# Softmax sums inverted through a DMA round trip for a dense output projection, and the diagonal cleared on GpSimd instead of masked on TensorE

## The chip, the core and the metric

The program runs on one core of one Trainium2 chip. Its time is the device time of that core in microseconds (us). Before the change the median of three runs is 1319.89 us (1318.75 to 1320.24).

The engines are named as the profile names them: PE is TensorE (PEld its weight loads), DVE VectorE, ACT ScalarE, POOL GpSimd, SP SyncE, which here issues all plain DMAs. Each engine works through its own list in order; they meet only at semaphores.

## The reference

For 8 batches of 512 tokens of width 256: layer norm, 16 heads of attention (width 16) over 512 context keys followed by the 512 own keys with a causal mask on the own part, an output projection with bias, a gated residual, a second layer norm, and one of eight expert feed-forward nets (width 1024) per token, chosen by the largest gate.

```python
dots = jnp.einsum('bhid,bhjd->bhij', q, k) * scale
mask = j_idx > i_idx + mem_len
dots = jnp.where(mask[None, None], -jnp.inf, dots)
attn = jax.nn.softmax(dots, axis=-1)
out = jnp.einsum('bhij,bhjd->bhid', attn, v)
out = out.transpose(0, 2, 1, 3).reshape(b, n, dim)
return out @ Wout + bout
...
x = x + jnp.tanh(g_xattn[0]) * _L0_xattn_ref(_layernorm(x), ctx_1024, Wq, Wkv, Wout, bout)
x = x + jnp.tanh(g_ffn[0]) * _L0_ffn_ref(_layernorm(x), w_red, wg, w1, b1, w2, b2)
```

## The kernel before, in words

The program has four stages: `setup` (constants), `project` (queries, keys and values of all batches, written to DRAM), `attend` (attention, output projection, second norm, gates and routing) and `experts` (40 tiles of 128 routed tokens). The change is in `attend`, with small consequences in `setup` and `project`.

`attend` goes through 8 batches b of 4 quads q (a quad is four heads), so 32 blocks; b = 0 and b = 7 are written out, b = 1 to 6 is a loop. A block has 16 steps u, four groups g of four heads. "(q, u)" below is step u of quad q; "(1, 10)" is quad 1, step 10.

* **Key scores** (`key_scores`, L1004): PE computes, keys on the partitions, the scores of one head into one of three PSUM banks `psS`; ACT takes the exponential (L943) into `wide`. Groups 0 and 1 are the context keys (two banks of 512 columns a step), groups 2 and 3 the own keys: group 2 two banks (512 and 384 columns), group 3 one bank of 256 + 128 columns. For own keys a 128 x 128 matmul (L1007) adds a mask of -1e30 above the diagonal to the diagonal block before ACT reads the bank.
* **Row maxima**: in the same step PE computes row scores of a later block (L985 to L987) into one of two banks `psA`, and DVE reduces them to a maximum (L683). The maxima come back, through a small transposition at u = 11 (`shift_rows`, L993, ACT copy L956 and a DMA of SP, L570), as extra rows of the next block's queries.
* **Values** (`values`, L1016): PE multiplies the exponentials of an earlier group with the values of the quad into `psO`; group 3 of a block is taken at u = 1 of the next block. Columns of ones beside the values make the softmax sums, which come out as further rows of `psO`.
* **Projection**: at u = 2 of the next block ACT copies `psO` to SBUF (L951). In the kernel before, a quad's copy stays spread out: 32 partitions to a head, of which 16 hold values and four the sums. POOL adds the four quads' tiles into `lsum` (`gather`, L630), which leaves each quad's sums in rows of their own, DVE takes reciprocals and copies them over the partitions (`sums`, L698 and L707, in eight pieces in quad 0 of the next batch), POOL multiplies (`divide`, L636), and PE projects each of four token tiles with four float32 matmuls of 128 rows (`project_out`, L1026), at (1, 2), (1, 4), (1, 6), (1, 8). The bias rides as one extra row.
* **The rest of a batch's tail** runs inside the next batch: DVE adds the residual (L732) and takes the norm's moments, POOL the inverse deviation (L623), ACT normalises (`normal`, L924, at (2, 2) and (2, 3)), PE transposes (L1034, (2, 6) and (2, 8)), reduces (L1042, (2, 10)), makes the logits (L1050, (2, 13)) and the ranks ((3, 5)), and POOL scatters the rows to DRAM (L642). The places are two tables, `TAIL_ROW` and `TAIL_COL` for PE, and `TAIL_DVE` for DVE.

SP's list in a block: 12 loads of the scores' operands for a later block (L119), one load of values (L125), in quads 0 and 1 half of an expert's second matrix (L594), and the DMA of the maxima (L570). After the last block, the last batch's tail runs by itself; there SP loads the experts' first matrices in four parts (L401), ACT and DVE or POOL split each into a high and a low bfloat16 part (L407, L413), and DVE's list has the first split ahead of the first residual.

Of the kernel before, what the change touches and what calls it, by code (L numbers as in the profile page):

```python
# [20 lines left out]
SN = DH // QUADS  # L21
# [107 lines left out]
def project(nc, c, ar, x, ctx, wq, wkv, parts_d, v_d):  # L129

    with ExitStack() as s:
# [46 lines left out]
        with nc.Block() as block:  # L178
# [39 lines left out]
            def _(pool):  # L218
# [9 lines left out]
                for p in range(2):  # L228
                    pool.memset(vs[p][:], 0.0).then_inc(ones_set, 1)
                    pool.wait_ge(ones_set, (1 + QUADS) * p + 1)  # L230
                    for q in range(QUADS):
                        pool.memset(vs[p][:, q, :, :, DH + SN * q:DH + SN * (q + 1)], 1.0).then_inc(ones_set, 1)
                        pool.wait_ge(ones_set, (1 + QUADS) * p + q + 2)
                    if p == 0:
                        rstd(0)
# [62 lines left out]
            def _(act):  # L298
# [21 lines left out]
                def body(i, p, last):  # L320
# [12 lines left out]
                    if isinstance(i, int) and i == 0:  # L333
                        act.wait_ge(ones_set, (1 + QUADS) * (p + 1))
# [81 lines left out]
def attend(nc, c, ar, x, w1, b1, w2, parts_d, v_d, rows_d):  # L416
# [7 lines left out]
    with ExitStack() as s:  # L424
# [12 lines left out]
        osb = sb("osb", [P, T], F32)  # L437
        lsum = sb("lsum", [P, T], F32)
        ot = [sb(f"ot{q}", [P, T], F32) for q in range(QUADS)]
# [32 lines left out]
        ge, gs = (a[0:1, 0:TILES * E].rearrange("p (t e) -> p t e", e=E) for a in (lsum, osb))  # L472
        b1n = osb[0:E * FC, 0:P]
# [15 lines left out]
        pv_done = sem("pv_done")  # L489
        shift_made, shift_in = sem("shift_made"), sem("shift_in")  # L490
        o_out, l_out, l_inv, r_out, ot_done = (sem(n) for n in ("o_out", "l_out", "l_inv", "r_out", "ot_done"))
        raw = [osb] + ot[1:]
# [29 lines left out]
        TAIL_ROW = {(1, 2): 0, (1, 4): 1, (1, 6): 2, (1, 8): 3, (2, 13): 7, (3, 5): 8}  # L522
        TAIL_COL = {(2, 6): 4, (2, 8): 5, (2, 10): 6}
# [37 lines left out]
        with nc.Block() as block:  # L561
            @block.sync
            def _(sp):
# [8 lines left out]

                sp.dma_start(b1n, b1.rearrange("e (c p) -> (e c) p", p=P)).then_inc(bias_in, 16)
# [4 lines left out]
                def body(b, first, last):  # L578
                    kind = (first, last)
                    for q in range(QUADS):  # L580
                        n = b * QUADS + q
                        bn, qn = (b, q + 3) if q == 0 else (b + 1, q - 1)
                        if q == 0 or not last:
# [3 lines left out]
                            load_v(sp, ar, v_d, bn, qn)  # L587
                        if q == 3:
# [14 lines left out]
                sp.wait_ge(row_out, 16 * NB * (B - 1))  # L603
                for w in range(4):
# [12 lines left out]
            def _(pool):  # L617
# [7 lines left out]
                def gather(b, q):  # L625

                    pool.wait_ge(o_out, QUADS * b + q + 1)
                    if q > 1:
# [890 lines left out]
```

## Time and profile before

| | us |
|---|---|
| median of three runs | 1319.89 |
| the profiled execution's own time | 1319.6 |
| its span, first to last instruction | 1317.9 |
| setup and project, to about | 201 |
| attend, to its last block's end, about | 1017.8 |
| tail of the last batch, to the experts' first row load | 1074.7 |
| experts, to the end of the span | 1317.9 |

Over the span PE is busy 1184.6 us (90%), DVE 872.5 (66%), ACT 718.7 (55%) and POOL 296.7 (23%); the mean granted clock of PE is 0.956 of full speed. The shares are means over stages with different limits, so a term of time has to be read in its stage. A batch inside the loop takes 100.0 us. Matmuls are pipelined: what one costs is read from its start to the start of the next, not from its duration.

### The profile page before, as it was taken

To read this page: it belongs to the slowest core of one execution; us is meant where nothing else is said; L and a number is where in the kernel's file an instruction comes from. 1 tells how busy PE (TensorE), PEld (TensorE's weight loads), DVE (VectorE), ACT (ScalarE), POOL (GpSimd) and SP (SyncE) were. 2 spreads that over 40 slices of the span, in tenths; PEclk is the share of its full clock that TensorE was granted. 3 is DMA by queue.
4 is the path that set the end of the run, shared out by engine and by line. 5 is a ranking of instruction groups with operands and counts; after the bars stand their busy time and mean duration, and the time that the engine had idled before them with its cause. 6 is when DMAs were issued, how large, how long until landed. Compare 5 with 4: busy or idle time off the path is not lost. (4 is left out here: it accounts for less than half of the span.)

```text
span 1317.9 us, 29188 instructions
## 1 busy us (share of the span) xinstructions
PE 1184.6 (90%) x9266; PEld 677.4 (51%) x9267; DVE 872.5 (66%) x1493; ACT 718.7 (55%) x1585; POOL 296.7 (23%) x275
## 2 busy tenths in 40 slices
PE   3998987999999999999999999999998429999997
PEld 1655552443544544444534444444442318999997
DVE  7443327778768768768768867867861636666765
ACT  1554550767567567566566566666666514444443
POOL 5433330001202202202202202202202421111111
PEclk9999995999999999999999999999999659999999
DMA  3599951747438437437536635634401646666663
GB/s 128 218 296 261 353 233 53 129 68 125 70 62 142 73 54 123 98 54 120 101 53 109 113 53 105 117 53 96 76 2 57 232 157 229 237 227 230 224 232 112
DMA packets 85381, 180.36 MB, mean 137 GB/s; under 512 B 11534, under 2 KB 52177, under 8 KB 79058
## 3 DMA queue, kind: packets, MB, share of 16 engines
q1 hardware_dynamic: 81874, 171.24, 52.2%
q0 software_dynamic: 3456, 8.46, 1.8%
q8 instruction: 29, 0.48, 0.1%
q14 instruction: 22, 0.18, 0.1%
HBM read 91.36 MB, written 46.35 MB: 104 GB/s over the span
## 5 line engine op out<-in xcount | busy, mean ns | idle before, releaser
L683 DVE TENSOR_REDUCE nm<-psA 128x1 f32<-128x640 f32 (+3 forms) x512 | 510.8, 1017 | 156.5 <-PE psA L987 153.6
L943 ACT ACTIVATE wide<-psS 128x512 f32<-128x512 f32 (+1 forms) x896 | 451.3, 573 | 245.2 <-PE psS L1007 126.4
L1004 PE MATMUL psS<-W 104*128 104x512 bf16 (+3 forms) x1024 | 298.7, 347 | 25.0 <-ACT wide L943 23.8
L1016 PE MATMUL psO<-wide,W 128*32 128x512 f32 (+3 forms) x2048 | 229.3, 532 | 0.0
L1004 PEld LDWEIGHTS psS<-W 104*128 104x128 bf16 x1024 | 92.4, 98 | 241.3 <-ACT wide L943 183.3
L985 PE MATMUL psA<-W 96*128 96x512 bf16 x512 | 201.8, 394 | 12.2 <-PEq L178 7.5
L986 PE MATMUL psA<-W 96*128 96x128 bf16 (+3 forms) x512 | 157.3, 307 | 0.0
L1344 ACT ACTIVATE g<-fH,b1T 128x128 f32<-128x128 f32 x320 | 91.5, 369 | 117.7 <-PE fH L1433 112.3
L1433 PE MATMUL fH<-hh,wide 128*128 128x128 bf16 x1920 | 122.1, 221 | 5.0 <-DVE hh L1370 5.0
L1433 PEld LDWEIGHTS fH<-hh,wide 128*128 128x128 bf16 x1920 | 115.2, 99 | 7.4 <-issue 5.7
L987 PE MATMUL psA<-mask_q,identb 128*128 128x128 bf16 x512 | 115.1, 225 | 0.0
L1444 PE MATMUL fY<-W,gh 128*128 x640 | 111.3, 273 | 0.4
L1007 PE MATMUL psS<-mask_k,identb 128*128 128x128 bf16 x512 | 99.2, 220 | 0.0
L278 DVE SCALAR_TENSOR_TENSOR rest<-psQ,part 128x512 f32<-128x512 f32 x48 | 32.0, 682 | 88.8 <-ACT part L311 82.6
L1444 PE MATMUL fY<-W,gl 128*128 x320 | 87.2, 273 | 0.0
L1324 POOL DMA_INDIRECT out_dram<-res,ids x40 | 39.5, 988 | 204.1 <-DVE res L1394 202.4
L987 PEld LDWEIGHTS psA<-mask_q,identb 128*128 128x128 bf16 x512 | 50.7, 99 | 66.5 <-issue 8.5
L630 POOL TENSOR_TENSOR lsum<-lsum,ot 128x512 f32<-128x512 f32 x16 | 20.2, 1265 | 285.6 <-ACT ot L951 278.9
L242 POOL TENSOR_TENSOR part<-rest,part 128x512 bf16<-128x512 f32 x48 | 55.9, 1168 | 100.9 <-ACT part L318 100.3
L1026 PE MATMUL psA<-wout,ot 128*128 128x256 f32 x256 | 64.8, 400 | 15.1 <-POOL ot L636 11.5
L985 PEld LDWEIGHTS psA<-W 96*128 96x128 bf16 x512 | 50.4, 98 | 45.7 <-DVE nm L683 13.9
L1016 PEld LDWEIGHTS psO<-wide,W 128*32 128x32 f32 x2048 | 43.8, 108 | 50.1 <-issue 32.0
(167 smaller groups left out, 1384.2 us busy)
## 6 DMA issues: line engine op xcount, KB each, us to landing
wide<-W SPq DMA_DIRECT2D x40, 1024.0 KB
W<-qk_parts SPq DMA_DIRECT2D x192, 128.0 KB, 5.2
qk_parts<-part SPq DMA_DIRECT2D x16, 1152.0 KB, 5.4
v_quads<-vs SPq DMA_DIRECT2D x8, 2048.0 KB, 7.6
W<-v_quads SPq DMA_DIRECT2D x32, 512.0 KB, 6.9
W<-qk_parts SPq DMA_DIRECT2D x192, 64.0 KB, 4.6
stage<-in_L_ffn_w_dram SPq DMA_DIRECT2D x16, 512.0 KB, 7.6
wide<-in_L_ffn_w_dram SPq DMA_DIRECT2D x4, 2048.0 KB, 7.8
```

The costliest lines, as they stand in the source:

```text
L683: dve.tensor_reduce(nm[q % 2][:, i, h:h + 1], ps[:, 0:TM + (i + 1) * P], AX.X, ALU.max, negate=True).then_inc(row_read, 1)
L943: act.activation(pr[g % 2][:, h, 512 * k:512 * k + width(bank)], psS[cols_r.bank(kind, "exp", q, u, k)][:, 0:width(bank)], ACT.Exp).then_i ...
L985: pe.matmul(ps[:, 0:TM], mine, ks[q][0:SROWS, h, 0:TM], start=True, stop=True)
L986: pe.matmul(ps[:, TM:nk], mine, ks[q][0:SROWS, h, TM:nk], start=True, stop=False)
L987: pe.matmul(ps[:, nk - P:nk], c["identb"][:], c["mask_q"][:], start=False, stop=True).then_inc(row_done, 1)
L1004: ins = pe.matmul(ps[:, at:at + nq], ks[q][0:SROWS + MROWS, h, kb * P:(kb + 1) * P], qs[q][0:SROWS + MROWS, h, q0:T], start=True, stop=not ...
L1007: ins = pe.matmul(ps[:, at:at + P], c["identb"][:], c["mask_k"][:], start=False, stop=True)
L1016: ins = pe.matmul(psO[32 * h:32 * h + 32, q0:T], vq[q][:, kb, h, :], pr[g % 2][:, h, at:at + T - q0], start=kb == 0, stop=kb == KB - 1)
L1026: ins = pe.matmul(ps[:, 0:D], ot[q][:, n * P:(n + 1) * P], c["wout"][:, q, :], start=q == 0, stop=q == QUADS - 1)
L1344: ins = act.activation(g[r % 2][:, f, :], psH[2 * (r % 2) + j][:, k, :], ACT.Gelu, bias=b1T[:, bass.ds(e * FC + f, 1)])
L1433: ins = pe.matmul(psH[2 * p + j][:, k, :], own[p][:, kc, a, f * P:(f + 1) * P], hh[p][:, kc, b, :], start=n == 1, stop=n == 3 * KC)
L1444: ins = pe.matmul(psY[p][:, 0:D], (gl if b else gh)[p][:, f, :], W2[:, bass.ds(at + (f * 2 + a) * D, D)], start=f == 0 and m == 0, stop=f ...
```

## The change

Two things are changed together.

**Projection.** ACT still copies `psO`, into one of two tiles `raw`. SP then packs it by DMA: per quad four DMAs of 16 rows into `pk` (two dense tiles of 128 rows for all heads) and four of one row each, the sums, into DRAM (`repack`). Once per batch SP reads the sums back as 128 x 64 (`collect`), DVE inverts them in one instruction (`inverse_sums`, at (0, 12)), SP writes them to DRAM and reads them back with 16 DMAs, each spreading a row over 16 partitions (`spread`). POOL adds the bias to the residual's input, and multiplies two tiles instead of four. PE projects with two matmuls per token tile instead of four. POOL's gathers and DVE's eight pieces go. The places of the tail move later by half a block or more.

**Mask.** The 16 mask matmuls of each block (L1007) go. Instead POOL zeroes the exponentials above the diagonal in SBUF after ACT has written them: `clear`, four `affine_select` of 128 x (4 heads x 128) float32 per block, two after step 11 and two after step 15. `values` of groups 2 and 3 waits for them.

```diff
-        TAIL_ROW = {(1, 2): 0, (1, 4): 1, (1, 6): 2, (1, 8): 3, (2, 13): 7, (3, 5): 8}
-        TAIL_COL = {(2, 6): 4, (2, 8): 5, (2, 10): 6}
+        TAIL_ROW = {(1, 10): 0, (1, 12): 1, (1, 14): 2, (2, 0): 3, (3, 4): 7, (3, 12): 8}
+        TAIL_COL = {(2, 12): 4, (2, 14): 5, (3, 1): 6}
...
+                def repack(n, q):
+                    sp.wait_ge(o_out, n + 1)
+                    for h in range(HQ):
+                        o, r = 64 * (q % 2) + DH * h, raw[q % 2]
+                        sp.dma_start(pk[q // 2][o:o + DH, :], r[32 * h:32 * h + DH, :]).then_inc(pk_in[q % 2], 16)
+                        sp.dma_start(sums_d[HQ * q + h:HQ * q + h + 1, :], r[32 * h + DH:32 * h + DH + 1, :]).then_inc(pk_in[q % 2], 16)
+
+                def collect(tb):
+                    for p in range(2):
+                        sp.wait_ge(pk_in[p], 2 * PK * (tb + 1))
+                    sp.dma_start(lc[:], sums_d.rearrange("h (c n) -> (h c) n", c=CH)).then_inc(l_in, 16)
+
+                def spread(tb):
+                    sp.wait_ge(l_inv, tb + 1)
+                    sp.dma_start(inv_d.rearrange("h (c n) -> (h c) n", c=CH), li[:]).then_inc(l_st, 16)
+                    sp.wait_ge(l_st, 16 * (tb + 1))
+                    for k in range(KC):
+                        for h in range(P // DH):
+                            o = P // DH * k + h
+                            sp.dma_start(hT[DH * h:DH * (h + 1), k, :], inv_d[o:o + 1, :].to_broadcast([DH, T])).then_inc(r_in, 16)
...
                             load_v(sp, ar, v_d, bn, qn)
+                        if q == 1 and not first:
+                            sp.wait_ge(ot_done, KC * b)
+                        if not (first and q == 0):
+                            repack(n - 1, (q - 1) % QUADS)
+                        if q == 0 and not first:
+                            collect(b - 1)
...
                             send_shift((q + 1) % QUADS, cols_r.count(b, kind, "shift", q))
+                        if q == 0 and not first:
+                            spread(b - 1)
...
                 sp.wait_ge(row_out, 16 * NB * (B - 1))
+                repack(B * QUADS - 1, QUADS - 1)
+                collect(B - 1)
+                spread(B - 1)
                 for w in range(4):
...
-                    for q in range(QUADS):
-                        pool.wait_ge(r_out, QUADS * tb + q + 1)
-                        pool.tensor_tensor(ot[q][:], raw[q][:], hT[:, q % 2, :], ALU.mult).then_inc(ot_done, 1)
+                    pool.wait_ge(x_in, 16 * (tb + 1))
+                    pool.tensor_tensor(xres[:], xres[:], c["boutb"][:].unsqueeze(1).to_broadcast([P, NB, D]), ALU.add).then_inc(xb_done, 1)
+                    pool.wait_ge(r_in, 16 * (P // DH) * KC * (tb + 1))
+                    for k in range(KC):
+                        pool.tensor_tensor(ot[k][:], pk[k][:], hT[:, k, :], ALU.mult).then_inc(ot_done, 1)
...
+                def clear(b, kind, q, g):
+
+                    for k, at in enumerate((0, 512) if g == 2 else (0, 2 * P)):
+                        diagonal = pr[g % 2][:, :, at:at + P]
+                        pool.wait_ge(col_read, cols_r.count(b, kind, "exp", q, 4 * g + 3, k if g == 2 else 0))
+                        pool.sem_inc(passed_pool, 1)
+                        pool.affine_select(out=diagonal, in_=diagonal, compare_op=ALU.is_ge, fill=0.0, base=0,
+                                           pattern=[[0, HQ], [1, P]], channel_multiplier=-1).then_inc(cleared, 1)
...
                 def body(b, first, last):
+                    kind = (first, last)
                     for q in range(QUADS):
...
+                        if q in (1, 3):
+                            split_w2(b, q // 2)
+                        if q == 2 and not first:
+                            rstd(b - 1)
+                        clear(b, kind, q, 2)
+                        clear(b, kind, q, 3)
                         if q == 0 and not first:
-                            gather(b - 1, QUADS - 1)
                             divide(b - 1)
...
+                        if q == 3 and not first:
+                            scatter(b - 1)
+                            pool.wait_ge(row_out, 16 * NB * b)
...
+                def inverse_sums(tb):
+
+                    dve.wait_ge(l_in, 16 * (tb + 1))
+                    dve.reciprocal(li[:], lc[:]).then_inc(l_inv, 1)
...
-                    if (q, u) in ((2, 2), (2, 3)):
-                        normal(b - 1, u - 2)
+                    if (q, u) in ((2, 9), (2, 10)):
+                        normal(b - 1, u - 9)
...
                         ins = pe.matmul(ps[:, at:at + nq], ks[q][0:SROWS + MROWS, h, kb * P:(kb + 1) * P],
-                                        qs[q][0:SROWS + MROWS, h, q0:T], start=True, stop=not causal)
-                        if causal:
-                            ins = pe.matmul(ps[:, at:at + P], c["identb"][:], c["mask_k"][:], start=False, stop=True)
+                                        qs[q][0:SROWS + MROWS, h, q0:T], start=True, stop=True)
...
                     pe.wait_ge(col_read, exped)
+                    if g >= 2:
+                        pe.wait_ge(cleared, 4 * n + 2 * (g - 2) + parts[-1] + 1)
...
-                    for q in range(QUADS):
-                        ins = pe.matmul(ps[:, 0:D], ot[q][:, n * P:(n + 1) * P], c["wout"][:, q, :], start=q == 0, stop=q == QUADS - 1)
+                    for k in range(KC):
+                        ins = pe.matmul(ps[:, 0:D], ot[k][:, n * P:(n + 1) * P], c["wout"][:, k, :], start=k == 0, stop=k == KC - 1)
```

In `project`, POOL sets each of the two value tiles `vs` to one with a single memset in place of a memset to zero and four strided ones; in `setup`, the output weights come in one DMA and are no longer cleared first.

Where instructions stand now. First PE at the end of a block's group 3, before; `psS` are key scores, `psA` row scores, `psO` values:

```order
L1016 MATMUL psO<-wide,W 32x512 x4
L1004 MATMUL psS<-W 128x256
L1007 MATMUL psS<-mask_k,identb 128x128
L1004 MATMUL psS<-W 128x128
L1007 MATMUL psS<-mask_k,identb 128x128
L985 MATMUL psA<-W 128x512
L986 MATMUL psA<-W 128x384
L987 MATMUL psA<-mask_q,identb 128x128
```

and the same place after:

```order
L1035 MATMUL psO<-wide,W 32x512 x4
L1023 MATMUL psS<-W 128x256
L1023 MATMUL psS<-W 128x128
L1005 MATMUL psA<-W 128x512
L1006 MATMUL psA<-W 128x384
L1007 MATMUL psA<-mask_q,identb 128x128
```

The two matmuls of `mask_k` have gone (L1007 of the new numbering is the row scores' own mask, which stays).

Then POOL in the loop's quads 0 and 1, before; `lsum` and `ot` belong to the projection, `stage` to the expert's second matrix:

```order
L630 TENSOR_TENSOR lsum<-lsum,ot 128x512
L635 REGISTER_ALU
L636 TENSOR_TENSOR ot<-osb,hT 128x512
L635 REGISTER_ALU
L636 TENSOR_TENSOR ot<-ot,hT 128x512
L635 REGISTER_ALU
L636 TENSOR_TENSOR ot<-ot,hT 128x512 x2
L657 ISA
L659 ISA
L659 COPY W<-stage 128x4x256
```

and after, where `wide` holds the exponentials:

```order
L678 AFFINE_SELECT wide<-wide 128x4x128
L676 REGISTER_ALU
L678 AFFINE_SELECT wide<-wide 128x4x128
L676 REGISTER_ALU
L678 AFFINE_SELECT wide<-wide 128x4x128 x2
L659 REGISTER_ALU
L660 TENSOR_TENSOR xres<-xres,boutb 128x1024
L661 REGISTER_ALU
L663 TENSOR_TENSOR ot<-pk,hT 128x512 x2
L685 ISA
L687 ISA
L687 COPY W<-stage 128x4x256
```

The multiplication now stands behind all four selects of quad 0, and the split of the second matrix and quad 1's selects stand behind the multiplication.

Last SP behind the last block, before:

```order
L565 DMA xres<-in_x_dram 128x4x256
L401 DMA wide<-in_L_ffn_w_dram 128x4x1024 x4
L611 TENSOR_LOAD padi
L611 ISA x2
L612 ISA
```

and after:

```order
L577 DMA pk<-raw 16x512
L578 DMA sums<-raw 1x512
L583 DMA lc<-sums 128x64
L587 DMA inv_sums<-li 128x64
L592 DMA hT<-inv_sums 16x512 x16
L398 DMA wide<-in_L_ffn_w_dram 128x4x1024 x4
```

The loads of the experts' first matrices (L401, now L398) stand behind the packing of the last quad (the last of its four pairs is shown) and the whole round trip of its sums.

## Rows read from the trace of the kernel before

**Rows 1.** Stretches, quads 0, 1, 2 of a batch: length, busy PE, PEld, DVE, ACT, POOL, clock.

```profile
319.96:341.82 21.86, 21.28 (x165) 9.26 (x164) 21.02 (x31) 14.77 (x31) 8.54 (x7) 1.00 0.62 106
341.82:370.49 28.67, 28.12 (x198) 14.96 (x197) 20.06 (x35) 15.24 (x31) 2.20 (x3) 1.00 0.46 80
370.49:398.09 27.60, 25.02 (x186) 11.28 (x185) 17.24 (x26) 18.54 (x39) 1.26 (x1) 1.00 0.43 65
```

**Rows 2.** Timeline, PE, a mask matmul in group 3: start, duration, line, idle in brackets.

```profile
433.53 0.22 PE L1007 MATMUL psS<-mask_k,identb 128*128 128x128 bf16 x1
433.59 0.22 PE L1004 MATMUL psS<-W 104*128 104x128 bf16 x1
```

**Rows 3.** Timeline, PE, one token tile of the projection and what follows it.

```profile
341.34 1.94 PE L1026 MATMUL psA<-wout,ot 128*128 128x256 f32 x8
343.12 0.60 PE L1004 MATMUL psS<-W 104*128 104x512 bf16 x2
```

**Rows 4.** Timeline, ACT: half of the normalisation in quad 2's first steps.

```profile
371.01 1.10 ACT L924 ACTIVATE xres<-row 128x256 f32<-128x256 f32 x2
```

**Rows 5.** Timeline, ACT: a block's last exponential.

```profile
436.40 0.49 ACT L943 ACTIVATE wide<-psS 128x384 f32<-128x384 f32 x1 [0.23 <-PE psS L1007]
```

**Rows 6.** Timeline, PE: first score behind step 10; the values of that last exponential.

```profile
430.51 0.38 PE L1004 MATMUL psS<-W 104*128 104x512 bf16 x1
...
439.70 0.64 PE L1016 MATMUL psO<-wide,W 128*32 128x256 f32 x8
```

**Rows 7.** Groups by shape: select, strided memset, multiplication, reciprocal: busy us, mean ns, idle.

```profile
L1181 POOL TENSOR_SCALAR_AFFINE_SELECT ident<-ident 128x128 f32<-128x128 f32 x1 | 0.3, 292 | 0.2 <-POOL mhalf L1178 0.2
...
L232 POOL MEMSET vs<- 128x128 f32 x8 | 5.9, 738 | 0.5
...
L636 POOL TENSOR_TENSOR ot<-osb,hT 128x512 f32<-128x512 f32 x8 | 10.1, 1268 | 78.2 <-DVE hT L707 78.2
...
L698 DVE RECIPROCAL lsum<-lsum 128x128 f32<-128x128 f32 x32 | 29.7, 937 | 14.5 <-POOL lsum L630 14.5
```

**Rows 8.** Timeline, SP's queue in a quad 0: the last loads, then the maxima.

```profile
421.77 0.41 SPq L594 DMA_DIRECT2D stage<-in_L_ffn_w_dram  x1
433.59 0.76 SPq L570 DMA_DIRECT2D W<-mT  x1
```

**Rows 9.** Two lines of SP's DMAs: issue duration in ns, min/median/max.

```profile
L119 SPq DMA_DIRECT2D W<-qk_parts x384: 324/375/1908, 69.0 to 925.9; - x192
...
L570 SPq DMA_DIRECT2D W<-mT x32: 711/746/922, 224.5 to 994.4; - x32
```

**Rows 10.** DMA issues: KB each, median us from issue to landing.

```profile
sorted_rows<-pad SPq DMA_DIRECT2D x9, 130.0 KB, 1.8
```

**Rows 11.** Timeline, POOL: the scatter of the last batch but one, first and last.

```profile
1006.88 1.11 POOL L642 DMA_INDIRECT sorted_rows<-row,slots  x1 [0.17 <-issue]
...
1010.83 0.96 POOL L642 DMA_INDIRECT sorted_rows<-row,slots  x1 [0.30 <-issue]
```

**Rows 12.** Timeline, all engines, behind the last block.

```profile
1015.96 0.87 ACT L943 ACTIVATE wide<-psS 128x384 f32<-128x384 f32 x2 [0.80 <-PE psS L1007]
...
1017.80 25.57 SPq L401 DMA_DIRECT2D wide<-in_L_ffn_w_dram  x4
...
1029.43 4.43 DVE L413 TENSOR_TENSOR W<-wide,W 128x4096 bf16<-128x4096 f32 x1 [1.83 <-ACT W L407]
...
1033.77 0.42 DVE L732 TENSOR_TENSOR row<-psA,xres 128x256 f32<-128x256 f32 x1
```

**Rows 13.** Timeline, DVE: copies in `project` beside POOL's memsets, and without.

```profile
8.74 7.91 DVE L287 COPY W<-sel 8x4096 bf16<-8x4096 bf16 x2 [0.30 <-PEq L1154]
...
24.77 2.29 DVE L287 COPY W<-sel 8x4096 bf16<-8x4096 bf16 x1
```

**Rows 14.** Timeline, POOL and DVE: two operations on SBUF at once.

```profile
401.42 2.14 POOL L662 TENSOR_TENSOR W<-stage,W 128x1024 f32 x1 [0.27 <-POOL W L659]
...
402.24 1.36 DVE L804 TENSOR_TENSOR pick<-cumr,oh 128x32 f32<-128x32 f32 x1
```

More of the change, by code:

```diff
@@ L436, in attend @@
         mT = [sb(f"mT{p}", [MROWS, T], BF16) for p in range(2)]
[L437 to L439 removed]
+        raw = [sb(f"raw{p}", [P, T], F32) for p in range(2)]
+        pk = [sb(f"pk{k}", [P, T], F32) for k in range(KC)]
+        ot = [sb(f"ot{k}", [P, T], F32) for k in range(KC)]
+        lc = sb("lc", [P, T // CH], F32)
+        li = sb("li", [P, T // CH], F32)
         xres = sb("xres", [P, NB, D], F32)
@@ L663, in body @@
-                        if q == 1 and not first:
-                            rstd(b - 1)
-                        if not first:
-                            if q == 3:
-                                scatter(b - 1)
-                                pool.wait_ge(row_out, 16 * NB * b)
+                        if q == 3 and not first:
+                            scatter(b - 1)
+                            pool.wait_ge(row_out, 16 * NB * b)
                 iterate(pool, body)
-                gather(B - 1, QUADS - 1)
@@ L840, in body @@
                                 maxima(rows_r.count(b, kind, "max", q, u), psA[rows_r.bank(kind, "max", q, u)], q + a[0], a[1], a[2])
-                            if q == 0 and u in SUMS and not first:
-                                sums(b - 1, SUMS[u])
+                            if (q, u) == (0, 12) and not first:
+                                inverse_sums(b - 1)
                             if not first:
@@ L890, in _ @@
                 iterate(dve, body)
-                for part in range(8):
-                    sums(B - 1, part)
+                inverse_sums(B - 1)
                 parts = tail(B - 1, B - 1, END, "end")
@@ L946, in body @@
                                     act.wait_ge(pv_done, 4 * n)
-                                    if q == 1 and not first:
-                                        act.wait_ge(ot_done, QUADS * b)
-                                    if q >= 2 and not first:
-                                        act.wait_ge(row_done, rows_r.count(b, kind, "tail", 3))
-                                    act.activation(raw[(q - 1) % QUADS][:], psO[:], ACT.Copy).then_inc(o_out, 1)
+                                    if q == 3 or not first:
+                                        act.wait_ge(pk_in[(q - 1) % 2], PK * (2 * b + (1 if q == 3 else 0 if q > 0 else -1)))
+                                    act.activation(raw[(q - 1) % 2][:], psO[:], ACT.Copy).then_inc(o_out, 1)
                                 if u == SHIFT_AT and not (last and q == QUADS - 1):
@@ L1125, in _ @@
                 iterate(pe, body)
-                values(cols_r.count(B - 1, END, "exp", QUADS - 1, 15, 0), QUADS - 1, 3)
+                values(B * QUADS - 1, cols_r.count(B - 1, END, "exp", QUADS - 1, 15, 0), QUADS - 1, 3)
                 for j in range(9):
@@ L1151, in setup @@
         sel_set = sem("sel_set")
-        load, wload, cleared, built, ints_set, tanh_done, step, norm_done, scaled, tr = (
-            sem(n) for n in ("g_load", "w_load", "cleared", "built", "ints_set", "tanh_done", "step", "wg_norm", "scaled", "wg_tr"))
+        load, wload, built, ints_set, tanh_done, step, norm_done, scaled, tr = (
+            sem(n) for n in ("g_load", "w_load", "built", "ints_set", "tanh_done", "step", "wg_norm", "scaled", "wg_tr"))
         with nc.Block() as block:
```

115 lines of the change are left out of this document (42 added, 73 removed).

## The prediction

> **What bounds the kernel now.** I read the busy time by stretch first, the stretches being the blocks of one batch. A block of quad 0 takes 21.86 us, and PE is busy 21.28 of it; quad 1, which holds the old projection, takes 28.67 with 28.12 busy [rows 1]. Quad 0 carries all of DVE's work on the sums (21.02 busy), and yet it is no longer than a block needs, so DVE and ACT have room and PE sets the pace of a block. Only quad 2 differs: 27.60 us with 25.02 busy; PE stands idle 2.6 us there, 2.0 more than in quad 0, while ACT, with the normalisation in its first steps [rows 4], is busiest. So inside the batches I count PE's issue time, from the start of a matmul to the start of the next. Behind the last block it is otherwise: the timeline there shows one chain, SP's load of the experts' matrices, ACT's split, DVE's split, and only then the first residual on DVE [rows 12]. There I count latencies.
>
> The profiled execution took 1319.6 us, 1.7 more than its span and 0.3 less than the median; the sum is made on it.
>
> **Masks taken off PE.** From a mask matmul's start to the next instruction's are 0.06 us (433.53 to 433.59 [rows 2]), though its row says 0.22. A block loses 16: 0.93 us at 0.058. In 32 blocks that is 29.7 us. All 16 stand in groups 2 and 3. Bounds: nothing, if another engine takes up the time, and 29.7 plus the little that ACT gains by getting its banks earlier. I take off a tenth, 3 us, for waits that may come up behind: PE has one more semaphore to wait for at three places of a block, and DVE's small tail operations now lie in groups 2 and 3 of quad 3. That tenth is chosen, not worked out. Term: -26.7.
>
> **The selects.** A select has 512 elements a partition in four runs of 128. No row shows it; one run of 128 took 0.29 us [rows 7], so four take between 0.29 and 1.17, if run lengths cost nothing more. POOL does pay for short runs: a strided memset of 128 elements in runs of four took 0.74, four times which is 2.95, the far upper end [rows 7]. I take 0.6, near the row of the same operation. Cover: a block's last exponential ends at 436.89 [rows 5], and the values that need it start at 439.70 [rows 6], 439.5 without the masks between. Two selects and a gap of 0.3 (POOL's, as between two splits [rows 14]) end at 436.9 + 0.1 + 0.6 + 0.3 + 0.6 = 438.5, so 1.0 us is left and the selects are free. At 1.17 each they end at 439.6, 0.1 late. The pair after step 11 has a longer cover, two steps and the values between. On POOL nothing is queued ahead of them that waits long, but for the multiplication in quad 0, below.
>
> **Projection on PE.** A token tile of eight records took 1.78 us (341.34 to 343.12 [rows 3]), and half of the records go. Quad 1 was 6.81 us longer than quad 0 [rows 1], and half of that is 3.4 us per batch. Seven of the eight batches are projected inside the loop: -23.8. Bounds 0 to 7 x 4 x 0.89 = 24.9. The eighth counts in the tail.
>
> **Quad 2.** The normalisation (two pieces of 1.10 us on ACT [rows 4]) moves from steps 2 and 3, where ACT writes two full banks a step, to steps 9 and 10. Of the 2.0 us of extra idle PE time some should go, but the transpositions now stand in PE's tightest group. I take 0.4 a batch, -3 us; bounds 0 and -14.
>
> **The round trip inside the loop.** In quad 0 SP is through its loads at 421.8 [rows 8]. A DMA's issue takes 0.38 us as the median of the operand loads and 0.75 for the maxima's broadcast [rows 9]; I take 0.45 with the gap, near the first, and keep 0.8 as the other end. Eight packing DMAs end at 425.4, land at 427.2 (1.8 us [rows 10]), and the collected sums are there at 429.5. DVE takes them at step 12, about where SP now sends the maxima, 433.6 less 0.6 of masks [rows 8]; its reduction ends near 433.9, and a reciprocal of 64 elements is half of 0.94 [rows 7]: 434.4. So DVE doesn't wait. Store and landing, 436.3; 16 issues, 443.5; landing, 445.3; two multiplications of 1.27 [rows 7], 447.9. PE wants them at (1, 10). In quad 0 the place behind step 10 is reached at 430.51 [rows 6], 430.2 without six masks, and in quad 1 one block later, 21.86 [rows 1] less 0.93: 451.1. That leaves 3.2 us: 0. Queued behind the 16 issues on SP are quad 1's 13 loads, which nobody needs in this block, a packing that waits for the product, half of the expert's matrix, and the maxima's DMA, which the next block's scores wait for. At 0.45 each they are through at 443.5 + 5.9 + 3.6 + 0.5 = 453.5, about when PE and ACT have the maxima ready behind step 11, with four steps of the block to come: 0 as well. POOL's split of the expert's matrix and quad 1's selects stand behind the multiplication, and have until step 13.
>
> **Start.** POOL's memsets slowed DVE's first copies: 7.91 us for two, 2.29 for one without them [rows 13]. With one short memset instead of five operations the second copy is free of it: -2, bounds 0 and -3.
>
> **Tail of the last batch.** Here the change costs. Before, SP issued the first load (L401) at 1017.80 [rows 12]. Now it comes behind this chain: last exponential, 1016.83; two selects, 1018.4; POOL's scatter of the batch before, which now stands behind them, four instructions and 4.9 us [rows 11], 1023.4; landing, 1025.2, for which SP waits before it packs; eight issues, 1028.8; landing, 1030.6; collecting, 1032.5; reciprocal, 1033.1; store, 1035; 16 issues, 1042.2. The load is 24.4 us late; with semaphores I take 25. Everything behind hangs on it: the load's time, ACT's split, DVE's split from 1029.43, and the first residual at 1033.77 as that ends [rows 12]. The halved projection is hidden there. Bounds: 22 with 0.35 a DMA, 33 with 0.8.
>
> **Sum.** 1319.6 - 26.7 - 23.8 - 3 - 2 + 25 = 1289.1. Faster by 30.
>
> **Rivals.**
> *The round trip is late in the loop.* With 0.8 a DMA the 16 issues end at 449.1 and the product comes at 453.5, 2.4 us after PE wants it; the row of the maxima's DMA (0.75, from SBUF and with a broadcast) speaks for it, the 384 rows of operand loads at 0.38 against [rows 9]. 7 x 2.4 = 17 and 8 more in the tail: 1314. It decides from 0.65 a DMA on.
> *The masks' time comes back.* PE's gain in groups 2 and 3 runs into the two banks that DVE empties, with the tail's small operations on top in quad 3. For it: DVE was busy 21.02 of quad 0's 21.86; against: that block was no longer for it [rows 1]. With half of the gain lost: 1303.
> *POOL and DVE shut each other out.* A DVE operation with two inputs in SBUF, `pick`, took 1.36 us and ended at 403.60, 0.04 after POOL's subtraction [rows 14]: it stood still beside POOL. If each of quad 3's four selects holds DVE for 0.6 us on PE's path, that is 2.4 x 7 = 17 us: 1306. Against: the maxima, which are DVE's bulk, read PSUM. The Trainium skill has this as a rule (SBUF — State Buffer, "SBUF: two separate sides"): the pair of ports that the two engines share is locked for a whole instruction, the loser waits in full. By that rule, the trace agrees.
> *Slower: the selects gate PE.* If a select takes t, values wait 2t + 0.4 - 2.6 us in each of 32 blocks from t = 1.1 on. From t = 1.6 all 30 us are gone (1.0 x 32), and at the strided memset's 2.95 it is 3.7 x 32 = 118 us: 1407. For it: the 0.74 of the short runs; against: runs here are 128 long [rows 7].
>
> **How the numbers follow.** The forecast has 0.60, with its own range of 1278 to 1300; the round trip late 0.10; masks' time back 0.13; the lock 0.04; slower by the selects 0.08; still more gained, under 1278 (quad 2 in full, a short tail), 0.05. The range 1278 to 1313 leaves out about 0.2. The measurement tells about 0.2%, 2.6 us, from no change. Of the late round trip I give 0.06 to faster, 0.03 to same and 0.01 to slower, since its price could fall on either side of 1314; the selects' case is slower, the rest faster: faster 0.88, same 0.03, slower 0.09.
>
> **What would show it.** A block of quad 0 or 3 at 20.9 to 21.1 us, quad 1 near 24.4, quad 2 near 26.3; selects near 0.6 us; values not idle for POOL; PE at (1, 10) not idle for POOL's product; the first load behind the last block 24 to 26 us after the last exponential, from 1.0 before. It is wrong if the selects take over 1.1 us, if SP's spreading DMAs are over 0.65 us apart, or if a block stays over 21.5 us.

## The result and the profile after

The changed kernel takes 1277.32 us (median of 4 runs, 1276.06 to 1280.01) against 1319.87 before: ratio 0.9682, 95% interval 0.9665 to 0.9699. It is faster by 42.6 us where 30 were forecast, and 0.7 us below the low end of the range. The profiled execution took 1277.94 us, 1.7 more than its span.

First the quads of one batch, 0 to 3, as the busy time by stretch shows them (columns as in [rows 1], which shows quads 0 to 2 of before; there a quad 3 takes 21.86 us):

```profile
593.42:614.19 20.77, 20.37 (x150) 8.33 (x149) 16.67 (x20) 14.66 (x31) 6.29 (x7) 1.00 0.55 128
614.19:638.83 24.64, 24.14 (x166) 11.04 (x165) 18.70 (x26) 14.99 (x32) 8.06 (x8) 1.00 0.79 137
638.83:662.33 23.50, 23.10 (x162) 9.57 (x161) 17.81 (x28) 18.05 (x39) 6.84 (x8) 1.00 0.55 84
662.33:684.96 22.63, 21.70 (x166) 9.44 (x164) 17.94 (x37) 14.83 (x33) 4.93 (x7) 1.00 0.53 97
```

Quad 0 lost 1.1 us and DVE's sums (21.02 busy before, 16.67 now). Quad 1 lost 4.0. In quad 2 PE stood idle 2.58 us before, 0.40 now. Quad 3, which took over the small operations, is 0.8 longer. A batch is 91.5 us in place of 100.0.

The blocks of the first batch carry no projection and no tail, so they price the masks alone. One of them before, and the same one after:

```profile
276.50:298.29 21.79, 21.38 (x166) 8.87 (x165) 16.28 (x19) 14.86 (x32) 1.27 (x1) 1.00 0.54 83
```

```profile
273.64:294.70 21.06, 20.61 (x150) 7.90 (x149) 16.27 (x19) 14.79 (x32) 5.56 (x6) 1.00 0.61 92
```

16 matmuls fewer on PE, 0.73 us less. The selects as a group (duration in ns, min/median/max; first and last start), and who waited for them:

```profile
L678 POOL TENSOR_SCALAR_AFFINE_SELECT wide<-wide x128: 625/634/646, 243.2 to 952.8; 128x512 f32<-128x512 f32 x128
...
  PE psO L1035: 1.6, 1
```

PE waited once, behind the very last block. There the timelines of ACT, POOL, SP and DVE show the chain that answers to [rows 12]:

```profile
951.19 0.87 ACT L964 ACTIVATE wide<-psS 128x384 f32<-128x384 f32 x2 [0.76 <-PE psS L1023]
...
952.22 1.22 POOL L678 TENSOR_SCALAR_AFFINE_SELECT wide<-wide 128x512 f32<-128x512 f32 x2 [2.17 <-ACT wide L964]
...
957.57 0.96 POOL L669 DMA_INDIRECT sorted_rows<-row,slots  x1 [0.30 <-issue]
...
960.19 0.51 SPq L577 DMA_DIRECT2D pk<-raw  x1
...
968.91 7.27 SPq L592 DMA_DIRECT2D hT<-inv_sums  x16
976.22 16.26 SPq L398 DMA_DIRECT2D wide<-in_L_ffn_w_dram  x3
...
987.66 4.42 DVE L410 TENSOR_TENSOR W<-wide,W 128x4096 bf16<-128x4096 f32 x1 [20.26 <-ACT W L404]
992.01 0.75 DVE L755 TENSOR_TENSOR row<-psA,xres 128x256 f32<-128x256 f32 x2
```

The last exponential ends at 952.06. The first load is issued 24.2 us later, and the first residual starts 39.9 us after that exponential, where it was 16.9 before. From it to the experts' first rows it is 40.7 us (40.9 before), and from there to the end 243.5 (243.2): behind the residual nothing changed.

### The profile page after: what moved, and what is told of

Same layout as the page of the kernel before. It is cut to its first block and busy times, and to the rows that moved or that the text cites. A ratio compares the mean times of both kernels' runs of the same rounds, so it can differ in the third digit from the quotient of the medians.

```text
span 1276.2 us, 28538 instructions
## 1 busy us (share of the span) xinstructions
PE 1126.8 (88%) x8626; PEld 620.4 (49%) x8627; DVE 829.7 (65%) x1405; ACT 711.7 (56%) x1585; POOL 336.6 (26%) x361
## 5 line engine op out<-in xcount | busy, mean ns | idle before, releaser
L964 ACT ACTIVATE wide<-psS 128x512 f32<-128x512 f32 (+1 forms) x896 | 445.8, 575 | 191.7 <-PE psS L1023 189.7
L1023 PE MATMUL psS<-W 104*128 104x512 bf16 (+3 forms) x1024 | 288.8, 346 | 15.8 <-ACT wide L964 14.3
L678 POOL TENSOR_SCALAR_AFFINE_SELECT wide<-wide 128x512 f32<-128x512 f32 x128 | 78.3, 635 | 456.8 <-ACT wide L964 456.8
L1023 PEld LDWEIGHTS psS<-W 104*128 104x128 bf16 x1024 | 79.8, 98 | 229.9 <-ACT wide L964 185.0
L1007 PE MATMUL psA<-mask_q,identb 128*128 128x128 bf16 x512 | 115.3, 225 | 0.0
L1007 PEld LDWEIGHTS psA<-mask_q,identb 128*128 128x128 bf16 x512 | 50.7, 99 | 66.4 <-issue 8.3
L1045 PE MATMUL psA<-wout,ot 128*128 128x256 f32 x128 | 37.7, 425 | 34.3 <-POOL ot L663 25.7
L1455 PEld LDWEIGHTS fY<-W,gh 128*128 128x128 bf16 x640 | 62.4, 97 | 10.1 <-issue 1.6
```

Of the source, the lines that this page charges most:

```text
L678: pool.affine_select(out=diagonal, in_=diagonal, compare_op=ALU.is_ge, fill=0.0, base=0, pattern=[[0, HQ], [1, P]], channel_multiplier=-1) ...
L964: act.activation(pr[g % 2][:, h, 512 * k:512 * k + width(bank)], psS[cols_r.bank(kind, "exp", q, u, k)][:, 0:width(bank)], ACT.Exp).then_i ...
L1007: pe.matmul(ps[:, nk - P:nk], c["identb"][:], c["mask_q"][:], start=False, stop=True).then_inc(row_done, 1)
L1023: ins = pe.matmul(ps[:, at:at + nq], ks[q][0:SROWS + MROWS, h, kb * P:(kb + 1) * P], qs[q][0:SROWS + MROWS, h, q0:T], start=True, stop=True)
L1455: ins = pe.matmul(psY[p][:, 0:D], (gl if b else gh)[p][:, f, :], W2[:, bass.ds(at + (f * 2 + a) * D, D)], start=f == 0 and m == 0, stop=f ...
```

## The experiments

Block lengths below are read between ACT's copies of `psO`, one a block.

**e1: the late places, on the kernel before.**

```
- TAIL_ROW = {..., (2, 13): 7, (3, 5): 8};  TAIL_COL = {(2, 6): 4, (2, 8): 5, (2, 10): 6}
+ TAIL_ROW = {..., (3, 4): 7, (3, 12): 8};  TAIL_COL = {(2, 12): 4, (2, 14): 5, (3, 1): 6}
- if (q, u) in ((2, 2), (2, 3)): normal(b - 1, u - 2)
+ if (q, u) in ((2, 9), (2, 10)): normal(b - 1, u - 9)
  (gates at (3, 7); DVE's operations from the logits on at (3, 4) to (3, 14))
```

> The kernel before, with only the later places of the batch's tail: normalisation at steps 9 and 10 of quad 2 in place of 2 and 3, transpositions, reduction, logits and ranks as far behind it as in the changed kernel, and DVE's small operations with them. The old projection, its places, the mask matmuls and DVE's sums stay. Theory: the term 'Quad 2' was too small; quads 2 and 3 together shrink from 49.5 us to 47.6 to 48.0 (1.5 to 1.8 a batch), the whole to 1307 to 1310 us. Rival, the prediction's size: 0.4 a batch, 1317 us. Rival, the extra gain of the changed kernel came from another part (the sums taken off DVE, the halved projection): no change, 1320 us.

Measured: 1359.61 us, ratio 1.0311 (1.0293 to 1.0328). The term itself came out as the theory had it: quads 2 and 3 took 24.29 and 23.30, together 47.59 where before has 49.46, 1.87 less a batch. Quad 2 of this run, in the columns of the first table:

```profile
693.95:718.24 24.29, 23.89 (x178) 10.44 (x177) 16.61 (x19) 18.15 (x39) 1.27 (x1) 1.00 0.56 81
```

PE idles 0.40 us in it. But quad 0 grew from 21.9 us to between 29.6 and 31.7, which no theory had. Timelines of POOL and DVE at its start, and under them one line of its waits (waiting, releaser: total us, times, longest):

```profile
527.74 0.96 POOL L642 DMA_INDIRECT sorted_rows<-row,slots  x1 [0.30 <-issue]
536.00 1.26 POOL L630 TENSOR_TENSOR lsum<-lsum,ot 128x512 f32<-128x512 f32 x1 [7.30 <-DMA sorted_rows<-row,slots]
...
537.29 0.95 DVE L698 RECIPROCAL lsum<-lsum 128x128 f32<-128x128 f32 x1 [7.52 <-POOL lsum L630]
...
PEld psA L985 <- DVE nm L683: 7.5, 2, 7.1
```

Later ranks mean a later scatter; POOL waits for its landing before it gathers the sums, DVE's reciprocal waits for the gathering, the maxima stand behind it, and PE behind the maxima. In these blocks the granted clock, too, is 0.84 to 0.89.

**e5: the same places, packed so that the scatter is early.** Ranks behind step 8 of quad 3, DVE's last operation at step 10.

> The kernel before with normalisation at steps 9 and 10 of quad 2, transpositions behind steps 12 and 14, and what follows packed as tightly as possible, so that the ranks end at step 10 of quad 3 (step 14 in the run before, step 7 in the kernel before). Theory: the places save 1.9 us a batch in quads 2 and 3 together (49.5 to 47.6), and quad 0 stays at 21.9 since POOL's scatter has landed before the sums of the last quad are gathered: 7 x 1.9 = 13, 1306 us. Rival: the scatter still lands after quad 0's start, the gather waits for it, DVE's reciprocal waits for that and the maxima stand behind it: quad 0 at 24 to 27 us, 1320 to 1340 us. Rival: it is the small operations, not the normalisation, whose place counts, and packing them loses the gain: quads 2 and 3 over 48.5, 1313 us or more.

Measured: 1303.28 us, ratio 0.9888 (0.9867 to 0.9909). Quad 0 is 21.91 again, which confirms the chain. Quad 2 is 24.27; quad 3 is 23.88, so packing costs 0.6 there and 1.31 a batch is left. The sum of the blocks fell by 16.4 us: six batches at 1.31, 3.8 in the last, and 4.7 because three of before's quad 2 ran at a granted clock of 0.94 (29.1 to 29.2 us), and none here. (0.94 is a mean: part of such a block runs at the lower of TensorE's two levels, 1.2 in place of 2.4 GHz.)

Normalisation and transpositions moved together in both runs, but the trace of before tells them apart. Timelines of ACT and PE there, at the start of the quad 2 of [rows 1]:

```profile
371.01 1.10 ACT L924 ACTIVATE xres<-row 128x256 f32<-128x256 f32 x2
371.99 1.09 ACT L943 ACTIVATE wide<-psS 128x512 f32<-128x512 f32 x2
...
372.64 0.39 PE L1004 MATMUL psS<-W 104*128 104x512 bf16 x1 [1.33 <-ACT wide L943]
...
372.94 1.11 ACT L924 ACTIVATE xres<-row 128x256 f32<-128x256 f32 x2
...
374.59 0.39 PE L1004 MATMUL psS<-W 104*128 104x512 bf16 x1 [1.01 <-ACT wide L943]
```

ACT does half of the normalisation and only then the exponential that frees PE's bank, twice; these two waits are 2.34 of the quad's 2.58 us of idle PE time. In e1's quad 2 PE waits for an exponential once, 0.4 us. So it is the normalisation's place that counts.

**e2: the masks off, on the kernel before.** Line 1007, the mask matmul, goes; nothing stands in its place.

> The kernel before without its mask matmuls on key scores and with nothing in their place: the causal mask of the second pass is left out. Theory, from the plain blocks of the changed kernel: 0.73 us a block, 32 x 0.73 = 23.4, so 1296.5 us. Rival, the full price of the prediction, 16 x 0.058 = 0.93 a block: 1290 us. Rival, the masks are worth more beside DVE's sums or in the tight quad 2 (over 1.2 a block there): under 1287 us.

Measured: 1303.07 us, ratio 0.9878 (0.9862 to 0.9895), 16.4 less. Plain blocks and quad 3 lost 0.73 to 0.78 (21.06 and 21.07), quad 1 0.91, as the theory has it or a little more; but quad 0 stayed at 21.9. There DVE, with its sums, is busy 21.06 of 21.90 us. That is 5 of the 7 us that are missing from the theory's 23.4; besides, five quads 2 ran at a granted clock of 0.94 here, where before has three. The theory missed DVE's limit, and so did the prediction.

**e3: the masks back, on the changed kernel.** Mask matmuls as before, selects and PE's wait for them out.

> The changed kernel with the mask matmuls back and without the selects: the projection of half the records and the new places alone. Theory: plain blocks at 21.8 us again, 32 x 0.73 = 23.4 more plus the 2 to 3 us that the last selects and the scatter behind them cost in the tail, taken off: 1298 us. Rival, full price of 0.93 a block: 1305 us. Rival, the masks were nearly free and the selects cost as much: within 5 us of the changed kernel, 1277 to 1282 us.

Measured: 1299.43 us, ratio 0.9848 (0.9831 to 0.9865), 22.1 over the changed kernel. Quads 21.55, 25.28 to 25.99, 24.29, 23.29; plain blocks 21.79. So taking the sums off DVE is worth 0.36 in quad 0, and quads 2 and 3 are e1's to 0.01. Quad 1 has two lengths. Where it has the longer one, the timelines of DVE and POOL show:

```profile
632.48 2.05 DVE L725 TENSOR_TENSOR mp<-nm,mp 128x16 bf16<-128x16 f32 x1
...
632.36 2.13 POOL L690 TENSOR_TENSOR W<-stage,W 128x1024 f32 x1 [0.27 <-POOL W L687]
```

DVE's subtraction of 16 elements, 0.17 us elsewhere, took 2.05 and ended 0.04 us after POOL's.

**e12: POOL's split moved away from it.**

```
+ if q == 1: pool.wait_ge(col_read, cols_r.count(b, kind, "exp", q, 11, 0))
  split_w2(b, q // 2)
```

> The run with the masks back, with POOL's split of the expert's matrix in quad 1 held until the exponential of step 11. In that run quad 1 took 25.28 us in the first steady batch and 25.94 to 25.99 in those after, and in those DVE's subtraction of 16 elements on the maxima took 2.0 us in place of 0.17 and ended 0.04 us after POOL's subtraction. Theory: POOL's operation holds a path to SBUF that DVE's needs for its two inputs; with the split away from it the subtraction takes 0.17 in every quad 1 and the quad 25.3: 0.66 x 6 = 4 less, 1295 to 1296 us, and the projection's own share of quad 1 is 28.67 - 25.28 = 3.4 us a batch. Rival: DVE's subtraction waits for something else, and quad 1 stays at 25.9: 1299 us.

Measured: 1296.68 us (1292.08 to 1299.88), ratio 0.9833 (0.9803 to 0.9864). The total is too scattered to tell 4 us, but in the trace the subtraction takes 0.17 and quad 1 25.28 or 25.29 in all six steady batches. The theory holds. The projection's own share is 28.67 - 25.28 = 3.4 us a batch.

**e4: no selects, no masks.**

> The changed kernel without the selects and without PE's wait for them: the causal mask of the second pass is left out. Theory: the selects are hidden in every block but the last; blocks within 0.1 us of the changed kernel's, and only the tail is 2 to 3 us shorter: 1274 to 1276 us. Rival, the selects hold values back or slow DVE beside them: 0.2 us a block or more, 1268 us or less. Rival, PE's three waits cost by themselves some 0.05 us each: 0.15 x 32 = 5, 1270 us.

Measured: 1276.33 us, ratio 0.9668 (0.9652 to 0.9684). Every steady quad is the changed kernel's to 0.01 us, and the first load comes 22.1 us after the last exponential in place of 24.2. The selects, and PE's waits for them, are free inside the loop.

**e6: every select three times.**

> The changed kernel with every select done three times, one behind the other. In the changed kernel the pair behind a block's last exponential ends 1.4 us after it and the values that need it start 2.2 us later. Theory: three times each is 6 x 0.62 and some 0.3 of semaphores, 4.0 us, so values start 0.4 to 0.5 us late in 32 blocks, 13 to 16 us, and the tail is 2.6 longer: 1293 to 1296 us. Rival, the prediction's margin (1.0 us left beside two selects of 0.6 and a gap): values 1.6 us late, 51 us: 1330 us. Rival, POOL's longer hold of a shared path slows DVE's operations too: DVE's maxima longer than 0.8 to 1.2 us, over 1310 us.

Measured: 1384.48 us, ratio 1.049 (1.0472 to 1.0509), far over the theory. In a plain block, timelines of POOL and PE, the changed kernel first and then this run:

```profile
290.15 1.22 POOL L678 TENSOR_SCALAR_AFFINE_SELECT wide<-wide 128x512 f32<-128x512 f32 x2 [3.60 <-ACT wide L964]
...
292.44 0.86 PE L1035 MATMUL psO<-wide,W 128*32 128x256 f32 x16
```

```profile
303.68 0.63 POOL L683 TENSOR_SCALAR_AFFINE_SELECT wide<-wide 128x512 f32<-128x512 f32 x1 [0.16 <-POOL wide L679]
...
304.46 1.23 PE L1040 MATMUL psO<-wide,W 128*32 128x256 f32 x16 [2.19 <-POOL wide L683]
```

In the changed kernel the pair ends at 291.37 and values start at 292.44: 1.07 us to spare, as the prediction had it (1.0), not the 2.2 of this expectation, which was read at quad 0 alone. A chained select takes 0.80 with its semaphore, and values came 2.2 us late. The block grew by more than that:

```profile
282.15:307.30 25.15, 22.75 (x150) 8.74 (x149) 16.20 (x18) 14.99 (x31) 10.32 (x14) 0.91 0.53 79
```

It is 4.1 us longer than the same block of the changed kernel above: PE idles 2.0 more, and, with the same 150 matmuls at a granted clock of 0.91 in place of 1.00, is busy 2.1 more.

**e9: SP's wait for the scatter moved behind the loads.**

> The changed kernel with one line moved: behind the last block SP waits for the scatter of the batch before only at its padding, not before it packs. Theory: packing starts 4 us earlier (956.1 in place of 960.2 us), the first load and all that hangs on it too: 1273 us, and the first load comes 20 us after the last exponential in place of 24. Rival: POOL, which stands in the same scatter and then prepares the residual input, is what the chain waits for: within 1.5 us of the changed kernel.

Measured: 1271.73 us, ratio 0.9645 (0.9628 to 0.9661). First load 19.3 us after the last exponential, first residual 35.0. The wait for the scatter was on the chain and cost 4.9.

**e7 and e10: the first load between packing and collecting**, with 2 spreading DMAs (e7) or the 16 (e10); no wait for the scatter in either.

> The changed kernel with another tail of the last batch: SP doesn't wait for the scatter before it packs, issues the first load of the experts' matrices between packing and collecting, and spreads the inverse sums with 2 DMAs in place of 16 (in the loop as well). Theory: the load starts 16 us earlier and stops being what the first residual waits for; that then waits for the product, which is 5 us earlier by the wait for the scatter and 5.5 by the spreading: first residual 10 to 16 us earlier, 1262 to 1268 us. Rival: the load's traffic holds up the collecting and spreading DMAs behind it on the same queue by its own 6 to 8 us: 1268 to 1275 us. Rival: the tail hangs on something else, ACT's and DVE's splits: 1275 us or more.

> As the run with the load behind the packing, but with the 16 spreading DMAs of the changed kernel in place of 2. Theory: two DMAs land 6 us after their issue, so that in the loop POOL's product comes too late for the projection (quad 1 at 25.5 in place of 24.6 us in most batches); with 16 the loop is that of the changed kernel, 5 us less, and the tail loses 1 to 3 us at the spreading: 1265 to 1267 us. Rival: quad 1's 0.9 us came from elsewhere: 1270 to 1272 us.

Measured: e7 1269.30 us, ratio 0.9614 (0.9595 to 0.9633); e10 1270.53, 0.963 (0.9614 to 0.9647). The load holds up the collecting DMA, as the rival said: in e7 the sums are there at 968.1, 6.8 us after its issue. In the loop e10 had the expected 24.64 in quad 1, but for another reason than the one given. SP's and POOL's timelines in e7's loop:

```profile
424.03 1.31 SPq L590 DMA_DIRECT2D hT<-inv_sums  x2
...
432.40 2.50 POOL L663 TENSOR_TENSOR ot<-pk,hT 128x512 f32<-128x512 f32 x2 [4.58 <-DMA hT<-inv_sums]
```

Counted from the start of the block (ACT's copy, here at 428.75), the product starts at 3.65 us; in the changed kernel's steady batches it starts at 4.00 to 4.14. So it comes earlier, not later, and just that made quad 1 longer, 25.5 in most batches, by e3's collision again. POOL's split follows the product. In the five long quad 1s of e7 it begins at 7.23 to 7.41, ahead of DVE's cast (7.27) or subtraction (7.48), and one of these takes 2.0 to 2.1 us beside it. In the one steady batch in which the product came at 3.99, the split began at 7.74, behind both, and quad 1 took 24.63, as in every steady batch of e10. The two DMAs land 7.1 us after the second is issued, the sixteen 1.8 us (the median of the DMA view) after theirs, so fewer issues gain little. In the profiled executions e10's loop is 4.2 us shorter than e7's, and its tail up to the experts' first rows 1.9 longer.

**e8: both first loads ahead of packing.**

> As the run with the load behind the packing, but both first loads of the experts' matrices are issued before packing. Theory: splits are all out of the way when the residuals come, but two loads, some 12 to 16 us of traffic, stand ahead of the packing's data: 1265 to 1272 us, not better than the load behind the packing. Rival: small DMAs pass the loads (other engines of the 16 are free): 1258 to 1263 us.

Measured: 1270.84 us, ratio 0.9627 (0.9606 to 0.9647): as the theory says, no better. Five of its six steady quad 1s are long by the same collision.

**e11: a tail put together from these.**

```
  sp: repack; collect; store of the inverse sums; load 0; 16 spreading DMAs; loads 1 to 3
- pool: low_w1(1)                 + dve: low_w1(1) with low_w1(2), ahead of the logits
- act: high_w1(3); copy 6; gates  + act: copy 6; gates; high_w1(3)
- sp.wait_ge(row_out, ...) ahead of repack   + behind the loads
```

> The changed kernel with another tail: no wait for the scatter before packing; the first load of the experts' matrices between the storing of the inverse sums and their 16 spreading DMAs, so that collecting and storing have the queue to themselves; DVE in place of POOL splits the second load, in the idle time ahead of the logits; ACT splits the fourth load behind the gates' exponentials. Theory: first residual near 981 us in place of 992, the token copy at 1.3 in place of 4.4 us with POOL silent, and 3.6 us less ahead of the logits: 16 to 18 us less than the changed kernel, 1259 to 1262 us. Rival: the second load, now split later, makes the fourth late and with it the experts' start: 1266 us or more.

Measured: 1264.43 us (1263.98 to 1265.93), ratio 0.9586 (0.957 to 0.9602): faster than both kernels, 12.9 us less than the changed one and 2.4 more than the theory's upper end. The first residual comes 32.5 us after the last exponential, and the experts' first rows 36.4 after that (40.7 in the changed kernel). The theory's 981 us would have been 28.9 behind the changed kernel's last exponential. What held the residual up is the collision once more, the other way round. Timelines of POOL and DVE:

```profile
972.53 6.67 POOL L664 TENSOR_TENSOR ot<-pk,hT 128x512 f32<-128x512 f32 x2 [13.15 <-DMA hT<-inv_sums]
...
972.83 5.24 DVE L410 TENSOR_TENSOR W<-wide,W 128x4096 bf16<-128x4096 f32 x1 [13.40 <-ACT W L404]
```

The two multiplications, 2.5 us in the changed kernel, took 6.67: the second stood until DVE's split was through at 978.07, and the residual hangs on the product. So the new tail set the split of the first load against the product; a run that keeps them apart was not made.

## Why the prediction missed

The forecast's terms and what the traces give, us in the whole run:

| term | forecast | measured | from |
|---|---|---|---|
| Start | -2 | -1.4 | first key score on PE, 223.25 to 221.85 |
| Masks | -26.7 | -22.7 | 0.7 in the first block, 21.4 in the 30 behind it (e12 against the changed kernel, without the clock's part), 0.6 in the last (e3) |
| Projection on PE | -23.8 | -23.7 | seven quad 1s, before against e12, 6 of them 3.39 |
| Sums off DVE, quad 0 | 0 | -2.2 | before against e12 |
| Quad 2 | -3 | -11.2 | 6 x 1.87, quads 2 and 3 together, e1 and e3 |
| Quads 2 and 3 of the last batch | in the terms above | -3.7 | before against e3, up to the last exponential |
| Clock in the loop | 0 | +0.2 | three slowed quads in either profile, 4.7 and 4.9 |
| Round trip in the loop | 0 | 0 | PE never waits for the product |
| Tail | +25 | +22.8 | last exponential to the experts' first rows |
| Experts | 0 | +0.3 | their first rows to the end |

They add up to -41.6, where the profiled executions differ by 41.7. A part of the last batch's 3.7 is the clock, which in before's profile falls twice there and in e3's not; how much was not told apart.

**The step that failed is the size of "Quad 2".** The prediction saw the 2.0 us of extra idle PE time in [rows 1] and had the cause right, the normalisation on ACT. But it took 0.4 of it, since "the transpositions now stand in PE's tightest group", and kept -14 as a bound. The range's low end of 1278 holds just about that whole bound (1289.1 - 11 = 1278.1), with nothing more gained elsewhere. The runs show that all of the extra idle time goes: PE idles 0.40 us in quad 2 with the normalisation at steps 9 and 10, as in a plain block, whether the masks are there (e1, e3, e5) or not. What comes back is 0.4 to 0.5 of idle time in quad 3 (e1 and the changed kernel). Of the 11.2 us by which the sum was too small, this is 8.2. The last batch, DVE's sums and the tail add 3.7, 2.2 and 2.2, and the masks, worth 4.0 less than forecast, take half of that back. That the total ends only 0.7 us outside the range is partly luck.

**Masks**: the mechanism was right, the size was not. The 0.06 us of [rows 2] run from the mask's start to the next, but the score matmuls are longer without them: from start to start, in the plain block, the 16 masks took 1.02 us, and the 32 score matmuls went from 6.76 to 7.03 us when they left. So 0.73 to 0.75 is the price in a plain block, less than the 0.83 that the forecast kept after it took off its tenth. The half that the rival gave back did not come back, except where DVE filled the quad (e2).

**Sums off DVE**: "that block was no longer for it" was read as room on DVE. With 21.0 of 21.9 us busy, DVE was a second bound; e2 shows that in quad 0 the masks' gain would have stopped there.

**Start**: the first copy of `psO` comes 2.1 us earlier, near the forecast's 2, but that is luck. 0.7 of it is the first block's masks, and the mechanism was not there. Lines of the views by source (duration in ns, min/median/max), before, after, and POOL's strided memsets of before:

```profile
L287 DVE COPY W<-sel x4: 2283/2330/5622, 8.7 to 27.0; 8x4096 bf16<-8x4096 bf16 x4
...
L284 DVE COPY W<-sel x4: 2276/2286/5623, 8.1 to 26.2; 8x4096 bf16<-8x4096 bf16 x4
...
L232 POOL MEMSET vs<- x8: 205/262/2235, 12.3 to 24.6; 128x128 f32 x8
```

Of the 7.91 us for two copies [rows 13] the first took 5.62, beside the large memset that both kernels have, and takes it still. The second took 2.37 and takes 2.28 now, so there was next to nothing to free. Of the 1.4 us by which PE's first key score is earlier, 0.65 are there when DVE's first copy starts (8.74 to 8.09); where the rest comes from was not looked into.

**The selects**: the estimate was right, 0.63 us (0.6), 1.07 us left (1.0), free. The upper bound was misread: the memsets' 0.74 [rows 7] is a mean of two at 2.23, which ended 0.15 us after DVE's copies beside them, and six at 0.21 to 0.27, so it shows no price of short runs. That a late select would cost was right, and steeper than priced: e6 loses 107 us.

**Round trip**: right. The issues are 0.455 us apart (0.45), the product ends at 436.06, and PE takes it up at 439.85: 3.8 us of slack (3.2). The working prices collecting at 2.3 us and storing at 1.9, though each is one issue and one landing; the 0.4 changes nothing.

**Tail**: right to 2 us. Behind the last exponential the first load came 23.2 us later than before (24.2 against 1.0), where 24.4 were worked out.

**The signs**: one sign of being wrong came, a block of quad 0 or 3 over 21.5 us. Quad 3 takes 22.63, not because the masks' time came back (with them, in e3, it takes 23.30) but because small operations moved into it.

**The lock of POOL and DVE** had 4 chances in 100 for quad 3's selects, and did not fall there. It was nearer elsewhere. In the changed kernel's quad 1:

```profile
621.81 0.18 DVE L727 TENSOR_TENSOR mp<-nm,mp 128x16 bf16<-128x16 f32 x1
...
622.01 2.13 POOL L690 TENSOR_TENSOR W<-stage,W 128x1024 f32 x1 [0.27 <-POOL W L687]
```

DVE was through 0.02 us before POOL began, and 0.02 to 0.04 in all six steady batches. Otherwise 0.66 us a batch would have gone, as in e3, or 0.9, as in e7. The forecast did not see this, so that it came out well is luck.

## What to carry to other kernels

When an engine idles in one stretch and not in its neighbours, look for the operation that ends each idle gap. If it is one that can be moved, price the move at the whole of the extra idle time, rather than a fifth, less what comes back where the operation goes: here 2.2 us went and 0.4 to 0.5 came back. Price a removed instruction by the length of a stretch without it, not by the distance to the next start; the neighbours change too. Read durations one by one before a mean of them, or of a merged row, is used as a price. And when work is moved later, follow what waits behind its last instruction into the next iteration: e1 lost 40 us because the next batch's first block waited for the scatter to land; with the scatter earlier, e5 gained.

## What was not expected of the hardware

A DVE operation with both inputs in SBUF stands still for as long as POOL's operation on SBUF lasts, if POOL began first: 16 elements took 2.05 us beside POOL's 2.13, and 0.17 us otherwise. The Trainium skill (SBUF — State Buffer, "SBUF: two separate sides") gives this as an exclusive lock of the ports that the two share; e3 and e12 agree with it. It goes both ways: in e11 a multiplication of POOL stood until DVE's split, which had begun first, was through. A cast of 4 elements shows it too, in the tail of e7, timelines of DVE and POOL:

```profile
987.01 7.24 DVE L759 CAST row<-tokf 128x4 int32<-128x4 f32 x1
...
986.29 7.93 POOL L410 TENSOR_TENSOR W<-wide,W 128x4096 bf16<-128x4096 f32 x1 [6.08 <-ACT W L404]
```

Both end within 0.03 us of each other; in e11, where POOL is silent, the cast takes 0.17. It has one input, so two inputs are not needed for this; the cast on the maxima stood still in e7 as well.

A wait of PE cost more than its own length: in e6 2.2 us of it made a block 4.1 us longer, with the granted clock at 0.91.
